# A vision-transformer block on one core: the last group's second LayerNorm and feed-forward in two parts

## What was changed

For the last group alone, the token tiles are taken in two parts, (0, 1) and (2). Each part has its own statistics, normalisation, transposes, up products over its own columns (228 and then 112), Gelu, down products and stores. The first part's statistics and normalisation stand on VectorE ahead of the third tile's residual addition. On TensorE the first two projections now stand together ahead of the last transposes of the attention. The counting of bank uses goes by a table of the sequence.

```diff
+def tile_parts(q):
+    return [(0, len(TILES))] if q < NQ - 1 else [(0, len(TILES) - 1), (len(TILES) - 1, len(TILES))]
+def columns(a, b):
+    return slice(TILES[a][0], TILES[b - 1][0] + TILES[b - 1][1])
...
 (TensorE)
-            def x2t(q, par, _):
-                pe.wait_ge(ln2_step, (q + 1) * 9)
-                banks = [post_use(q, POST_XT + k) for k in range(KC)]
+            def x2t(q, par, part):
+                a, b = tile_parts(q)[part]
+                pe.wait_ge(ln2_step, q * 9 + 3 * b)
+                banks = [post_use(("x2t", q, part, k)) for k in range(KC)]
...
-                    last = nc.tensor.matmul(bank[:, 0:NT], w[:, c:c + 128], x[:, :], start=(i == 0),
+                    last = nc.tensor.matmul(bank[:, cols], w[:, c:c + 128], x[:, cols], start=(i == 0),
...
-                    if slot in TAIL_WO:
-                        wo(q - 1, 1 - par, TAIL_WO[slot])
+                    if slot == 0:
+                        wo(q - 1, 1 - par, 0)
+                        wo(q - 1, 1 - par, 1)
                 wo(q - 1, 1 - par, 2)
-                x2t(q - 1, 1 - par, 0)
-                for m in range(MH):
-                    up(q - 1, 1 - par, m)
-                for j in range(3):
-                    down(q - 1, 1 - par, j)
+                for part, (a, b) in enumerate(tile_parts(q - 1)):
+                    x2t(q - 1, 1 - par, part)
+                    for m in range(MH):
+                        up(q - 1, 1 - par, part * MH + m)
+                    for j in range(a, b):
+                        down(q - 1, 1 - par, j)
...
 (ScalarE)
-                x2t(q - 1, 1 - par, 0)
-                for m in range(MH):
-                    up(q - 1, 1 - par, m)
+                for part in range(2):
+                    x2t(q - 1, 1 - par, part)
+                    for m in range(MH):
+                        up(q - 1, 1 - par, part * MH + m)
...
 (VectorE)
-                for j in range(3):
-                    wo(q - 1, 1 - par, j)
+                wo(q - 1, 1 - par, 0)
+                wo(q - 1, 1 - par, 1)
                 norm2(q - 1, 1 - par, 0)
                 norm2(q - 1, 1 - par, 1)
+                wo(q - 1, 1 - par, 2)
+                norm2(q - 1, 1 - par, 2)
                 x2t(q - 1, 1 - par, 0)
-                for j in range(3):
-                    down(q - 1, 1 - par, j)
+                norm2(q - 1, 1 - par, 3)
+                down(q - 1, 1 - par, 0)
+                down(q - 1, 1 - par, 1)
+                x2t(q - 1, 1 - par, 1)
+                down(q - 1, 1 - par, 2)
```

More of the change, by code:

```diff
@@ L103, with post_sequence @@
 RING = 4
-POST_WO, POST_XT, POST_UP, POST_DOWN = 0, 3, 5, 5 + MH
-POST_USES = POST_DOWN + 3
+def tile_parts(q):
+    return [(0, len(TILES))] if q < NQ - 1 else [(0, len(TILES) - 1), (len(TILES) - 1, len(TILES))]
+def columns(a, b):
+    return slice(TILES[a][0], TILES[b - 1][0] + TILES[b - 1][1])
+def post_sequence():
+    order = []
+    for q in range(NQ):
+        order += [("wo", q, j) for j in range(len(TILES))]
+        for part, (a, b) in enumerate(tile_parts(q)):
+            order += [("x2t", q, part, k) for k in range(KC)]
+            order += [("up", q, part * MH + m) for m in range(MH)]
+            order += [("down", q, j) for j in range(a, b)]
+    return {use: k for k, use in enumerate(order)}
+POST_AT = post_sequence()
 LAG_SUMS, LAG_PROBS, LAG_VALUES = 1, 2, 3
@@ L177 @@
 PRE_AT = pre_sequence()
-TAIL_WO = {0: 0, 1: 1}
-assert POST_USES % 2 == 0
 def positional_windows():
@@ L362, in pre_at, with post_at @@
             return k % 2, k // 2 + 1
-        def post_count(q, n):
-            return q * (POST_USES // 2) + (n // 2 + 1)
+        def post_at(use):
+            k = POST_AT[use]
+            return k % 2, k // 2 + 1
         def lagged(q, par, slot, lag):
@@ L466, in store_quad @@
                 for j, (t0, rows) in enumerate(TILES):
-                    sp.wait_ge(post_evac[(POST_DOWN + j) % 2], post_count(q, POST_DOWN + j))
+                    bank, count = post_at(("down", q, j))
+                    sp.wait_ge(post_evac[bank], count)
                     sp.dma_start(out_rows[q * NT + t0:q * NT + t0 + rows, :],
@@ L525, in bias @@
                 pool.wait_ge(h_ld[par], (q - par) * 24 + 48)
-                wait(pool, post_evac[0], post_count(q - 2, POST_WO + 2))
-                wait(pool, post_evac[1], post_count(q - 2, POST_WO + 1))
+                if q > 1:
+                    for j in (1, 2):
+                        bank, count = post_at(("wo", q - 2, j))
+                        pool.wait_ge(post_evac[bank], count)
                 nc.gpsimd.tensor_tensor(h_bo[:, par], h_in[:, par],
@@ L530, in bias, with rstd, rstd2 @@
                                         ALU.add).then_inc(hbo_done, 1)
[L532 to L537, removed]
+            def rstd(q, step, rstd_step, mv, out, part, a, b):
+                pool.wait_ge(step, q * 9 + 3 * a + 2 * (b - a))
+                nc.gpsimd.tensor_tensor(out[:, a:b], mv[:, a:b, 1], eps[:, a:b], ALU.add).then_inc(rstd_step, 1)
+                pool.wait_ge(rstd_step, 2 * (q + part) + 1)
+                nc.gpsimd.tensor_tensor(out[:, a:b], out[:, a:b], neg_half[:, a:b], ALU.pow).then_inc(rstd_step, 1)
+            def rstd2(q, n):
+                part, last = divmod(n, 2)
+                if not last:
+                    rstd(q, ln2_step, ln2_rstd_step, ln2_mv, ln2_rstd, part, *tile_parts(q)[part])
             def normalize(where):
@@ L550, in _ @@
             work = {
-                "norm1": lambda q, par, part: part or rstd(q, ln1_step, ln1_rstd_step, ln1_mv, ln1_rstd),
-                "norm2": lambda q, par, part: part or rstd(q, ln2_step, ln2_rstd_step, ln2_mv, ln2_rstd),
+                "norm1": lambda q, par, part: part or rstd(q, ln1_step, ln1_rstd_step, ln1_mv, ln1_rstd, 0, 0, 3),
+                "norm2": lambda q, par, n: rstd2(q, n),
                 "bias": bias,
@@ L565, in tail @@
                     normalize(lagged(q, par, slot, LAG_SUMS))
-                work["norm2"](q - 1, 1 - par, 0)
+                for part in range(2):
+                    work["norm2"](q - 1, 1 - par, 2 * part)
             split(0)
@@ L737, in weighted_values, with post_use @@
                 last.then_inc(ot_full, 1)
-            def post_use(q, n):
-                wait(pe, post_evac[n % 2], q * (POST_USES // 2) + n // 2)
-                return post_ps[n % 2]
+            def post_use(use):
+                bank, count = post_at(use)
+                wait(pe, post_evac[bank], count - 1)
+                return post_ps[bank], post_full[bank]
             def wo(q, par, j):
                 t0, rows = TILES[j]
-                n = POST_WO + j
-                bank = post_use(q, n)
+                bank, full = post_use(("wo", q, j))
                 images = -(-(t0 + rows) // T)
@@ L756, in wo, with up @@
                                             start=(c == 0), stop=(c == OC - 1))
-                last.then_inc(post_full[n % 2], 1)
-            def x2t(q, par, _):
-                pe.wait_ge(ln2_step, (q + 1) * 9)
-                banks = [post_use(q, POST_XT + k) for k in range(KC)]
+                last.then_inc(full, 1)
+            def x2t(q, par, part):
+                a, b = tile_parts(q)[part]
+                pe.wait_ge(ln2_step, q * 9 + 3 * b)
+                banks = [post_use(("x2t", q, part, k)) for k in range(KC)]
                 for k, (row, rows) in enumerate(((0, KA), (KA, KB))):
-                    n = POST_XT + k
-                    bank = banks[k]
-                    for j, (t0, tokens) in enumerate(TILES):
+                    bank, full = banks[k]
+                    for j in range(a, b):
+                        t0, tokens = TILES[j]
                         last = nc.tensor.transpose(bank[0:rows, t0:t0 + tokens], x2[0:tokens, j, row:row + rows],
                                                    ident[0:tokens, 0:tokens])
-                    last.then_inc(post_full[n % 2], 1)
-            def up(q, par, m):
-                n = POST_UP + m
+                    last.then_inc(full, 1)
+            def up(q, par, n):
+                part, m = divmod(n, MH)
+                cols = columns(*tile_parts(q)[part])
                 c = WIN + m * 128
-                bank = post_use(q, n)
+                bank, full = post_use(("up", q, n))
                 if m == 0:
@@ L779, in up @@
                     if m == 0 and i in (0, 3):
-                        k = i // 3
-                        pe.wait_ge(post_evac[(POST_XT + k) % 2], post_count(q, POST_XT + k))
-                    last = nc.tensor.matmul(bank[:, 0:NT], w[:, c:c + 128], x[:, :], start=(i == 0),
+                        xt_bank, count = post_at(("x2t", q, part, i // 3))
+                        pe.wait_ge(post_evac[xt_bank], count)
+                    last = nc.tensor.matmul(bank[:, cols], w[:, c:c + 128], x[:, cols], start=(i == 0),
                                             stop=(i == len(passes_of) - 1))
```

(81 more changed lines are left out.)

## The computation

```python
h = tokens(x)                                  # (32, 85, 192)
h = h + attention(layernorm(h)) @ Wo + bo      # 8 heads, keys 64, values 96
hid = gelu(layernorm(h) @ in_weight.T + in_bias)   # 768 wide
h = h + hid @ out_weight
```

## Baseline

| | |
|---|---|
| time, median of three runs | 458.1 us |
| the profiled execution's time | 456.3 us |
| its span in the profile | 453.7 us |
| TensorE busy (matmul) | 404.1 us, 89% |
| VectorE busy | 243.1 us, 54% |
| ScalarE busy | 206.6 us, 46% |
| GpSimd busy | 91.0 us, 20% |
| mean granted TensorE clock | 0.962 |

### Profiler output for the unedited kernel

One profiled execution on the slowest core, in us unless ns is written; L12 is line 12 of the kernel. 1 busy time (PEld: TensorE's weight loads), 2 busy tenths in 40 slices (PEclk: granted clock), 3 DMA queues, 4 the chain that ended last, 5 costly groups with the idle time before them and its releaser, 6 DMA issues.

```text
span 453.7 us, 12179 instructions
## 1 busy us (share of the span) xinstructions
PE 404.1 (89%) x4968; PEld 370.6 (82%) x4968; DVE 243.1 (54%) x645; ACT 206.6 (46%) x416; POOL 91.0 (20%) x122
## 2 busy tenths in 40 slices
PE   3995877878999999999999999999999999879967
PEld 2994766767898989898988898989898989769856
DVE  0123235468463946395648664766567565673320
ACT  0022435543548354745474537454645466345421
POOL 3014303132121202130212121212121121121100
PEclk9998798986999999999999999999999999979989
DMA  7996045354153404431434234323432234310000
GB/s 262 377 316 212 0 98 130 74 146 103 31 124 88 107 23 118 104 88 39 105 95 96 52 98 102 90 60 75 119 91 65 52 99 100 84 43 2 27 0 23
DMA packets 43688, 44.47 MB, mean 98 GB/s; under 512 B 27008, under 2 KB 35728, under 8 KB 43632
## 3 DMA queue, kind: packets, MB, share of 16 engines
q1 hardware_dynamic: 42144, 42.72, 36.0%
q10 hardware_dynamic: 1456, 0.95, 0.8%
q0 software_dynamic: 32, 0.02, 0.1%
HBM read 20.11 MB, written 15.23 MB: 78 GB/s over the span
## 4 chain that ended last, share of the span: by engine, by line
PE 61%; ACT 12%; DVE 12%; issue 8%; DMA 4%; POOL 2%; SPq 0%; ACTq 0%; POOLq 0%; DVEq 0%
PE post_ps L755 11%; PE pre_ps L648 9%; PE pre_ps L662 9%; PE post_ps L782 6%; PE ot_ps L734 5%; PE post_ps L796 4%; PE s_ps L704 3%; PE pre_ps L681 3%; PE pt_ps L716 3%; PE pre_ps L679 2%; ACT qr_sb L856 2%; ACT arena_p L886 2%; DVE st_sb L1065 2%; DVE xn L1020 2%; PE pre_ps L605 2%
## 5 line engine op out<-in xcount | busy, mean ns | idle before, releaser
L546 POOL TENSOR_TENSOR arena_p<-arena_p,precip 85x340 f32<-85x340 f32 x64 | 47.9, 749 | 236.9 <-DVE precip L1086 234.7
L1084 DVE TENSOR_REDUCE psums<-arena_p 85x4 f32<-85x340 f32 x64 | 31.4, 491 | 51.6 <-ACT arena_p L886 51.4
L755 PE MATMUL post_ps<-w_o,arena_o 128*114 128x192 f32 (+1 forms) x288 | 51.8, 330 | 0.8 <-ACT arena_o L904 0.8
L796 PE MATMUL post_ps<-w_out,hid 128*114 128x192 f32 (+1 forms) x288 | 51.5, 330 | 0.7 <-ACT hid L916 0.7
L895 ACT COPY arena_p<-pt_ps 85x340 f32<-85x340 f32 x64 | 27.9, 437 | 52.8 <-PE pt_ps L716 52.2
L886 ACT ACTIVATE arena_p<-shifted 85x340 f32<-85x340 f32 x64 | 30.3, 484 | 46.7 <-DVE shifted L1075 46.6
L796 PEld LDWEIGHTS post_ps<-w_out,hid 128*114 128x114 f32 (+1 forms) x288 | 45.7, 178 | 1.6 <-ACT hid L916 1.0
L755 PEld LDWEIGHTS post_ps<-w_o,arena_o 128*114 128x114 f32 (+1 forms) x288 | 45.6, 178 | 1.6 <-issue 1.0
L679 PE MATMUL pre_ps<-p_sb,qr_sb 64*64 64x127 f32 x512 | 37.3, 286 | 3.5 <-DVE x_lo L1037 1.4
L1053 DVE COPY arena_r<-pre_ps 106x508 f32<-106x508 f32 x32 | 21.9, 684 | 33.6 <-PE pre_ps L681 33.6
L734 PE MATMUL ot_ps<-arena_p,arena_v 85*32 85x85 f32 x1536 | 36.6, 244 | 3.1 <-ACT arena_p L895 2.5
(11 more groups left out here) (110 smaller groups left out, 851.4 us busy)
## 6 DMA issues: line engine op xcount, KB each, us to landing
r_scratch<-arena_r SPq DMA_DIRECT2D x64, 127.0 KB
arena_r<-r_scratch SPq DMA_DIRECT2D x32, 212.5 KB
arena_v<-v_tiles SPq DMA_DIRECT2D x16, 240.0 KB
arena_v<-in_w SPq DMA_DIRECT2D x4, 576.0 KB, 10.6
arena_v<-v_tiles SPq DMA_DIRECT2D x16, 144.0 KB
arena_r<-in_pix SPq DMA_DIRECT2D x2, 768.0 KB, 7.7
r_scratch<-arena_r SPq DMA_DIRECT2D x32, 43.7 KB
out_h<-y_sb SPq DMA_DIRECT2D x16, 85.5 KB
```

Source lines behind the costliest of these rows:

```text
L546: nc.gpsimd.tensor_tensor(probn[:, buf], prob[:, buf], precip[:, buf].unsqueeze(2).to_broadcast([T, HH, T]), ALU.mult).then_inc(probn_done, 1)
L755: last = nc.tensor.matmul(bank[0:rows, 0:D], ot_sb[:, c, t0:t0 + rows], w_o[:, c, :], start=(c == 0), stop=(c == OC - 1))
L796: last = nc.tensor.matmul(bank[0:rows, 0:D], hid[:, m, t0:t0 + rows], w_out[:, m, :], start=(m == 0), stop=(m == MH - 1))
```

## Measured

Run time stayed within half a per cent, up by 0.38%.

The changed kernel takes 458.1 us (median of 20 runs, 455.14 to 460.2), the kernel before 456.09 us over 20 runs (the 458.1 us quoted above was the median of its first three). The ratio is 1.0038 with a 95% interval of 1.0023 to 1.0053: slower by about 1.7 us. So the kernel before is really some 2 us faster than those three runs made it look. The profiled execution of the changed kernel took 457.87 us, its span is 456.0 us.

What follows compares the result with a forecast made beforehand. TensorE was taken to set the pace of the last group's tail. From 458.1 us, 3.4 us of saved wait and four added costs left about nothing, and about half of 1.9 us of clock loss returned: 457.0 us, range 454.0 to 469.0.

Steps and rivals of the forecast that it cites:

- pieces of the tail that cancel: Last group's tail on TensorE: 3.4 us of wait saved, four added costs come back, leaving about nothing.
- a gain of 0.95 us in clock: Last group's up products: 30 at 0.16 are 4.7 us but took 6.57; about half of these 1.9 us comes back.
- the shorter wait: Between third output projection and first up product: 5.05 us shrinks to an estimated 1.7, so 3.4 us go.
- the price of the narrow up products: Last group's feed-forward: sixty narrow up products replace thirty wide ones, 0.11 and 0.07 us each, 0.6 us more in all.
- the new order of the projections, with its uncovered copy: Both projections precede the last transposes, so the 0.44 us copy behind these is no longer covered: about 0.6 us.
- the wait between the parts: Between tile 1's down products and tile 2's up products: new wait for evacuation, transposes, cast and difference, about 1.5 us.
- the second handoff: Last group's tail: a second handoff from the activation to the down products, about 0.6 us.
- The feared case: Narrow fp32r up products at plain f32 rate: 18 us instead of about 5.3, kernel about 468; slower by over 1% 0.43.

## Review

### Why the prediction was wrong

The forecast was 457.0 us, a little under the 458.1 us then known for the kernel before, from pieces of the tail that cancel and a gain of 0.95 us in clock. The time was 458.1 us against 456.09 us before (20 runs each), slower by 0.38%. It lay inside the range given, 454 to 469 us, and 1.1 us from the forecast, but the change went the other way. That the number came so near is luck: the forecast started from the median of three runs, which was 2 us too high, and that hid most of the miss.

**The main cause: going through the feed-forward twice adds more to TensorE's path than the shorter wait takes off.** In the two kernels with useless products in TensorE's waits, which both keep the full clock, the tail is 25.81 us before and 28.07 us after the change; the wait for LayerNorm shrinks by 3.19 us, and the added pieces are worth 5.45. The largest is the up products, 7.84 us in two parts against 5.19 in one. With only the second pass through the feed-forward undone, the early statistics and the new order kept, the ratio to the kernel before is 0.998 (0.9952 to 1.0008), against 1.0038 (1.0023 to 1.0053) for the whole change.

**The step that failed: the price of the narrow up products, "by columns 0.11 and, with the weight load, 0.07 us each, or 0.6 us more in all".** It is for sixty products of 228 and 112 columns in place of thirty of 340. They cost 2.65 us more (7.84 against 5.19 us at the full clock), not 0.6. The products with 228 columns took 0.11 us as forecast, but those with 112 took 0.11 as well, and no run shows the 0.07: each still loads 128 stationary columns. In a kernel that left out half of the stationary columns, and with them half of the layer's output, the 112-column products came 0.06 us apart. So a product over a third of the tokens costs two thirds of one over all of them (0.11 against 0.157 us): 60 x 0.11 - 30 x 0.157 = 1.9 us. The other 0.75 us were not in the forecast at all: with two banks in turn, a chunk waits until Gelu has read the one two before, and products that finish sooner wait longer. In the first part the third chunk's first product came 0.26 us behind the one before it instead of 0.11, just after Gelu's end; with 340 columns it came 0.17 us behind, where the others are 0.157 apart. Beyond the products themselves (60 x 0.11 = 6.6, 30 x 0.157 = 4.7) such waits and the start and end of each stretch take 1.24 us in the two parts and 0.49 us in one. By its own pieces the forecast had the tail 0.1 us shorter at an unchanged clock; it was 2.26 us longer, and 2.05 us of that difference are the up products.

**The clock was mis-sized too.** The forecast took 1.9 us as lost to the low clock before (6.57 - 4.7) and half of that back. But thirty up products take 5.19 us at the full clock, with their waits for Gelu and the ends, so that profile lost 1.38 us. By the times, useless products in the waits gain 2.6 us in the kernel before and 2.0 in the changed kernel; the 0.6 us between them lie within the noise, which allows both nothing and the 0.95 us forecast. The one pair of profiles points the other way: the tail lost 1.4 us to the clock before (27.19 against 25.81) and 3.0 after the change (31.03 against 28.07). That filled waits keep the clock up is shown; that shorter but more waits give half of it back is not. In the changed kernel's own profile it fell at 446.4 us instead of 438, on the last ten up and all the last down products, and cost 1.06 us of up and 1.90 us of down products (4.79 against 3.73, 4.09 against 2.19).

**What held.** The shorter wait saved 3.19 us (forecast 3.4), the new order of the projections, with its uncovered copy, cost 0.57 (0.6; with the old order put back, the stretch to the end of the third projection took 8.74 us again instead of 9.31, and the wait behind it stayed 1.87), the wait between the parts 1.55 (1.5), the second handoff 0.42 (0.6). The down products took 0.25 us more, which was not forecast. The feared case, narrow fp32r products at the rate of plain f32 ones, with about 468 us, did not come: 228 columns at 0.11 us are 0.48 ns a column, that rate would have been 1.76. (By the forecast's own terms that case is 457.0 + 18 - 5.3 = 469.7 us, not 468.)

The new wait between the parts could be had back: with the third tile's transposes in two free banks ahead of the first part's down products, the second up products follow without a gap, and the kernel took 455.24 us, ratio 0.9985 (0.9962 to 1.0008) to the kernel before. That can't be told from no change: of the 2.26 us more at the full clock, 2.26 - 1.55 = 0.7 us are left without that wait.

Open: why the clock fell where it did in one execution or another. It fell at 436, 438, 446 and 447 us in the tails of different profiles, not at all in others whose waits were as empty, and, in the kernel before but not in the changed one, at 96 us, where both do the same.

### What to carry to other kernels

Before a product is cut along its moving columns, look at the stationary columns that each piece loads again. Here 340 moving columns took 0.157 us and both 228 and 112 took 0.11, the time of loading 128 stationary columns: below that a smaller piece costs the load, and cutting doubles the loads. Splitting a serial tail pays only if the second part's own chain (transposes, casts, Gelu, handoff) hides behind the first part's products. Here that took two banks of their own for the second part's transposes, issued ahead of the first part's down products. To see whether a low clock explains a difference, fill the waits of both kernels with useless products and compare those two, over many runs: one pair of profiles here differed by 1.5 us for reasons ahead of the changed code.

### What was not expected of the hardware

- The fp32r product with 128 stationary columns had a floor of 0.11 us at the full clock with 228 and 112 moving columns alike, and of 0.215 us at the half clock (447.12, 447.33, 447.55 us in the changed kernel's profile). The weight load slows with the clock too: its records grew from 0.19 to 0.33 us.
- Useless products are worth time. Twelve of them in the tail of the kernel before, inside waits, made it faster by 0.58% (0.35 to 0.81%), 2.6 us; in its profile the following products kept 2.4 GHz.
- One and the same kernel meets low-clock stretches in different places: the profiled execution of the kernel before lost about 1.5 us at 96 to 100 us that the changed one did not, as much as the whole effect of the change.
